# Where the expert weights are transposed and split: ten experts whole in the first route and split by GpSimd in the attention, six in the second route

**Profile.** How to read it: one execution, slowest core, us unless ns; L and a number is a source line. 1 busy time by engine, 2 the same in 40 slices (tenths; PEclk the granted TensorE clock), 3 DMA queues, 4 the chain that set the end, 5 groups by cost and what they waited for, 6 DMA issues and landing times. The chain is left out here.

```text
span 2976.7 us, 38007 instructions
## 1 busy us (share of the span) xinstructions
PE 2351.9 (79%) x11549; PEld 1600.6 (54%) x11550; DVE 1554.3 (52%) x2180; ACT 1264.6 (42%) x2058; POOL 1000.8 (34%) x730
## 2 busy tenths in 40 slices
PE   4767676654899992589999989654549999999996
PEld 2222222353899991233333332353349999999996
DVE  6999999733555555267676767343312222222221
ACT  4665654222555450266566665222312233332222
POOL 3789886220000003313122220027213333333332
PEclk7999998755899995799999999755569999999998
DMA  5031120349665544333222231419967777767644
GB/s 201 1 120 50 64 114 0 115 179 352 232 220 199 190 169 124 113 96 94 86 81 90 65 94 38 157 61 365 371 215 200 200 198 180 183 169 199 140 80 104
DMA packets 198075, 439.73 MB, mean 148 GB/s; under 512 B 24790, under 2 KB 62690, under 8 KB 191768
## 3 DMA queue, kind: packets, MB, share of 16 engines
q1 hardware_dynamic: 166104, 367.27, 36.0%
q0 software_dynamic: 31872, 71.26, 11.1%
HBM read 288.46 MB, written 154.09 MB: 149 GB/s over the span
## 5 line engine op out<-in xcount | busy, mean ns | idle before, releaser
L2019 PE MATMUL PS<-W,xh 128*128 x1792 | 456.1, 327 | 18.1 <-SPq L1962 18.1
L1663 DVE TENSOR_REDUCE mx<-PS 128x1 f32<-128x512 f32 x512 | 338.5, 687 | 188.0 <-PE PS L1471 187.7
L361 PE MATMUL PS<-hC,ident 128*128 128x512 f32 x512 | 276.9, 670 | 137.0 <-DVE hC L580 137.0
L1590 ACT ACTIVATE PT<-PS 128x512 f32<-128x512 f32 x512 | 292.3, 596 | 161.9 <-PE PS L1480 158.2
L1978 POOL DMA_INDIRECT Y<-ob,slots x112 | 177.0, 1581 | 461.5 <-ACT ob L2088 353.9
L2019 PEld LDWEIGHTS PS<-W,xh 128*128 128x128 f32 x1792 | 314.2, 188 | 18.5 <-issue 18.5
L254 POOL TENSOR_TENSOR dB<-Bt,du 128x1024 f32<-128x1024 f32 x128 | 300.2, 2360 | 68.2 <-DVE PS L573 66.4
L573 DVE TENSOR_TENSOR_SCAN PS<-PS,dB 128x1024 f32<-128x1024 f32 x128 | 293.8, 2295 | 27.5 <-ACT PS L486 13.2
L2019 PE MATMUL PS<-W,xl 128*128 x896 | 287.6, 321 | 0.0
L361 PEld LDWEIGHTS PS<-hC,ident 128*128 128x128 f32 x512 | 96.2, 205 | 302.4 <-DVE hC L580 223.3
L2088 ACT ACTIVATE ob<-PS,slots 128x512 f32<-128x512 f32 x112 | 77.2, 689 | 414.0 <-DMA Y<-ob,slots 211.5
(11 more groups left out here) (299 smaller groups left out, 4854.4 us busy)
## 6 DMA issues: line engine op xcount, KB each, us to landing
WX<-turnedt SPq DMA_DIRECT2D x16, 4352.0 KB, 15.1
W<-WX SPq DMA_DIRECT2D x272, 256.0 KB
w<-in_L_ffn_w_dram SPq DMA_DIRECT2D x64, 1024.0 KB, 7.3
HK<-parts SPq DMA_DIRECT2D x192, 128.0 KB, 1.8
kqT<-HK SPq DMA_DIRECT2D x128, 192.0 KB
Bt<-BCD SPq DMA_DIRECT2D x16, 1024.0 KB, 6.6
Ct<-BCD SPq DMA_DIRECT2D x16, 1024.0 KB, 4.6
rawdt<-in_L_ffn_w_down_dram SPq DMA_DIRECT2D x16, 704.0 KB, 17.5
```

Of the source, the lines that this page charges most:

```text
L361: last = pe.matmul(PS[:, YB, :], ident[:, :], hC[:, g % 2, j, :], start=False, stop=(r % CB == CB - 1 and j == NP2 - 1))
L1590: act.activation(a.PT[:, n % PSLOT, t, :], PS[:, 2 + u % 2, :], ACT.Exp, scale=float(HD) ** -0.5).then_inc(s.P, 1)
L1663: dve.tensor_reduce(mx[:, g % 2, t, n % GH:n % GH + 1], PS[:, u % 2, :], AX.X, ALU.max).then_inc(s.mx, 1)
L2019: last = pe.matmul(PS[:, 1 + 2 * (u % 2) + x, 0:F1], a[:, u % 2, c, :], weight(slot, at + (x * DC + c) * F1, F1), start=(c == 0 and n == 0 ...
```

**Timings so far.**

| | us |
|---|---|
| device time, median of 3 (2983.81 to 2984.85) | 2983.89 |
| the profiled execution: its own time | 2978.28 |
| the profiled execution: span of the profile | 2976.7 |
| PE busy | 2351.9 (79%) |
| DVE busy | 1554.3 (52%) |
| ACT busy | 1264.6 (42%) |
| POOL busy | 1000.8 (34%) |

**Computes.**

```python
def _L1_xattn_ref(x, ctx, pos_map, ctx_pos_map, Wq, Wkv, Wout, bout):    # x (4, 512, 512), ctx (4, 512, 256), 32 heads of 16
    ...
    q = apply_axial_rope(q, pos_map)
    k = apply_axial_rope(k, ctx_pos_map)
    scale = 1.0 / np.sqrt(HEAD_DIM).astype(np.float32)
    logits = jnp.einsum('bqhd,bkhd->bhqk', q, k) * scale
    ...
def _moe_forward(x, gate_w, w_gate, w_up, w_down):    # E = 16 experts, MOE_D = 352, d = 512, K = 6
    b, s, d = x.shape
    T = b * s
    h = x.reshape(T, d)
    logits = h @ gate_w.T
    scores = jax.nn.softmax(logits.astype(jnp.float32), axis=-1)
    topk_w, topk_idx = jax.lax.top_k(scores, K)
    cw = jnp.zeros((T, E), jnp.float32)
    cw = cw.at[jnp.arange(T)[:, None], topk_idx].add(topk_w)
    y = jnp.zeros((T, d), x.dtype)
    for e in range(E):
        g = h @ w_gate[e].T
        u = h @ w_up[e].T
        out = jax.nn.silu(g) * u @ w_down[e].T
        y = y + cw[:, e:e + 1].astype(x.dtype) * out
```

**Modification.** The first route now turns ten experts, 0 to 9. It does so whole: TensorE transposes, ScalarE copies the float32 result, and a store of 17 KB for each partition goes to a new DRAM tensor WR; VectorE has no part in it. TensorE turns the first pair before the matmuls that count the tokens, the others behind them. The low and high parts of these ten experts are made in the attention, in 80 pieces of 544 columns. For each, SyncE loads a piece from WR, GpSimd copies it as the high part and subtracts it in place for the low part, and SyncE stores both to WX, with three buffers for each part. The pieces have ticks: one for each of 15 heads in the first three batches, and two for each head from head 96 on, 82 ticks in all. At tick w SyncE loads piece w (behind the stores of piece w - 3, which tick w - 1 issued) and stores piece w - 2. GpSimd's loop over chunks of the rotations is put in order of steps, so that the pieces can stand between. The second route turns six experts, 10 to 15, as before. The order of parts in WX is changed so that both high parts stand together.

```diff
 WALL = 2 * WG + 2 * WD
-GUH, GUL, DNH, DNL = 0, WG, 2 * WG, 2 * WG + WD
-TURNED = 6
+WRAW = WG + WD
+GUH, DNH, GUL, DNL = 0, WG, WRAW, WRAW + WG
+TURNED = 10
 TURNS = 2 * DC + len(FC)
...
     def pool_set(pool):
-        pool.memset(turned[:, :, DNH:WALL].bitcast(F32), 0.0).then_inc(s_set, 1)
+        for at in (DNH, DNL):
+            pool.memset(turned[:, :, at + 2 * D:at + 3 * D].bitcast(F32), 0.0).then_inc(s_set, 1)
...
-            act.wait_ge(s_set, 1)
+            act.wait_ge(s_set, 2)
...
+def whole_turner(k, sb, sem, name, e0, e1, banks):
...
+    raw = sb(f"raw{name}", [P, 2, 2, len(FC), D])
+    rawd = sb(f"rawd{name}", [P, 2, DC, F1])
+    turned = sb(f"turned{name}", [P, 2, WRAW])
...
+        def store(i, u):
+            e = i * 2 + (e0 + u)
+            sp.wait_ge(s_copy, i * (2 * TURNS) + ((u + 1) * TURNS + 2))
+            sp.dma_start(k.WR[bass.ds(e, 1)].rearrange("o p n -> p (o n)"), turned[:, u]).then_inc(s_store[u], 16)
+
+        with sp.Fori(0, PAIRS - 1, 1) as i:
+            for u in range(2):
+                store(i, u)
+                load(sp, i * 2 + (e0 + u + 2), u)
+        for u in range(2):
+            store(PAIRS - 1, u)
+        for u in range(2):
+            sp.wait_ge(s_store[u], 16 * PAIRS + 16)
...
+    def scalar(act):
+        act.wait_ge(s_set, 1)
+        act.sem_inc(s_copy, 2)
+        for u in range(2):
+            act.sem_inc(s_store[u], 16)
+        with act.Fori(0, PAIRS, 1) as i:
+            for u in range(2):
+                act.wait_ge(s_store[u], i * 16 + 16)
+                for g in range(TURNS):
+                    act.wait_ge(s_wT, i * (2 * TURNS) + (u * TURNS + g + 1))
+                    f = g - 2 * DC
+                    m, n, at = (P, F1, g * F1) if f < 0 else (FC[f], D, WG + f * D)
+                    act.activation(turned[0:m, u, at:at + n], PS[0:m, banks[(u * TURNS + g) % 2], 0:n], ACT.Copy).then_inc(s_copy, 1)
+
+    def tensor(pe, i0, i1):
+        def pair(i):
+            for u in range(2):
+                pe.wait_ge(s_raw[u], i * 80 + 80)
+                for g in range(TURNS):
+                    n = u * TURNS + g
+                    pe.wait_ge(s_copy, i * (2 * TURNS) + (n + 1))
+                    bank = PS[:, banks[n % 2], :]
+                    if g < 2 * DC:
+                        for f, m in enumerate(FC):
+                            last = pe.transpose(bank[:, f * P:f * P + m], raw[0:m, u, g // DC, f, (g % DC) * P:(g % DC + 1) * P], ident[0:m, 0:m])
+                    else:
+                        f = g - 2 * DC
+                        for c in range(DC):
+                            last = pe.transpose(bank[0:FC[f], c * P:(c + 1) * P], rawd[:, u, c, f * P:f * P + FC[f]], ident[:, :])
+                    last.then_inc(s_wT, 1)
+
...
-    turner = expert_turner(k, sb, sem, "t0", 0, TURNED, (4, 5))
+    turner = whole_turner(k, sb, sem, "t0", 0, TURNED, (4, 5))
...
-        turner.scalar(act, 0, turner.pairs)
+        turner.scalar(act)
...
     def _(pe):
         tensor(pe)
+        turner.tensor(pe, 0, 1)
         pe.wait_ge(s.hot, 1)
         h = hot[:, :, :].rearrange("p t e -> p (t e)")
         pe.matmul(PS[:, 3, 0:T * E], k.tri[:, :], h, start=True, stop=True)
         pe.matmul(PS[:, 3, T * E:2 * T * E], k.ones[:, :], h, start=True, stop=True).then_inc(s.cnt, 1)
-        turner.tensor(pe, 0, turner.pairs)
+        turner.tensor(pe, 1, turner.pairs)
...
-        turner.vector(dve, 0, turner.pairs)
...
+        k.WR = nc.dram_tensor("WR", [TURNED, P, WRAW], F32).ap()
...
+SPLIT = 544
+NSPLIT = TURNED * WRAW // SPLIT
+
+
+def split_ticks():
+
+    return [(n, 0) for n in range(HEADS - NH) if 4 <= n % NH < 19] + [(n, t) for n in range(HEADS - NH, HEADS + 2) for t in (0, 2)][0:NSPLIT + 2 - 45]
...
+    low, high = sb("low3", [P, 3, SPLIT]), sb("high3", [P, 3, SPLIT], F32R)
...
+        def load_weights(w):
+            if w >= 3:
+                sp.wait_ge(s.ws[w % 3], 32 * (w // 3))
+            e, at = w * SPLIT // WRAW, w * SPLIT % WRAW
+            sp.dma_start(low[:, w % 3, :], k.WR[e, :, at:at + SPLIT]).then_inc(s.wl[w % 3], 16)
+
+        def store_weights(w):
+            e, at = w * SPLIT // WRAW, w * SPLIT % WRAW
+            sp.wait_ge(s.wh, w + 1)
+            sp.wait_ge(s.wd, w + 1)
+            sp.dma_start(k.WX[e, :, at:at + SPLIT], high[:, w % 3, :].bitcast(F32)).then_inc(s.ws[w % 3], 16)
+            sp.dma_start(k.WX[e, :, WRAW + at:WRAW + at + SPLIT], low[:, w % 3, :]).then_inc(s.ws[w % 3], 16)
...
             if 0 <= n + KS - 1 < HEADS:
                 load_head(n + KS - 1)
+            for t in (0, 2):
+                if (n, t) in ticks:
+                    tick = ticks.index((n, t))
+                    if tick < NSPLIT:
+                        load_weights(tick)
+                    if 2 <= tick < NSPLIT + 2:
+                        store_weights(tick - 2)
+        for r in range(3):
+            sp.wait_ge(s.ws[r], 32 * len(range(r, NSPLIT, 3)))
 
     @block.gpsimd
...
+        def split_weights(w):
+            pool.wait_ge(s.wl[w % 3], 16 * (w // 3 + 1))
+            pool.tensor_copy(high[:, w % 3, :], low[:, w % 3, :]).then_inc(s.wh, 1)
+            pool.wait_ge(s.wh, w + 1)
+            pool.tensor_tensor(low[:, w % 3, :], low[:, w % 3, :], high[:, w % 3, :].bitcast(F32), ALU.subtract).then_inc(s.wd, 1)
+
+        for step in range(TB * FIRST, TB * LAST):
+            for kind, *x in finished(step - 11):
+                if kind == "y":
+                    low_part(x[0])
+            for kind, *x in finished(step - 8):
+                if kind == "y":
+                    without_high(x[0])
+            for kind, *x in finished(step - 2):
+                if kind == "y":
+                    rotated(x[0])
+            if (step // TB, step % TB) in ticks:
+                tick = ticks.index((step // TB, step % TB))
+                if 1 <= tick < NSPLIT + 1:
+                    split_weights(tick - 1)
```

More of the change, by code:

```diff
@@ L830, in expert_turner, with load, sync_first, sync_rest @@
     return t
+def whole_turner(k, sb, sem, name, e0, e1, banks):
+    PS, ident = k.PS, k.ident
+    LAST = FC[-1]
+    PAIRS = (e1 - e0) // 2
+    raw = sb(f"raw{name}", [P, 2, 2, len(FC), D])
+    rawd = sb(f"rawd{name}", [P, 2, DC, F1])
+    turned = sb(f"turned{name}", [P, 2, WRAW])
+    s_wT, s_copy, s_set = sem(f"s_wT{name}"), sem(f"s_wcopy{name}"), sem(f"s_wset{name}")
+    s_raw, s_store = [sem(f"s_raw{name}{r}") for r in range(2)], [sem(f"s_store{name}{r}") for r in range(2)]
+    def load(sp, e, u):
+        for x, weight in enumerate(("L1_ffn_w_gate", "L1_ffn_w_up")):
+            w = k.ins[weight][bass.ds(e, 1)]
+            sp.dma_start(raw[:, u, x, 0:2, :], w[:, 0:2 * P, :].rearrange("o (c p) d -> p (o c) d", p=P)).then_inc(s_raw[u], 16)
+            sp.dma_start(raw[0:LAST, u, x, 2, :], w[:, 2 * P:F1, :].rearrange("o p d -> p (o d)")).then_inc(s_raw[u], 16)
+        w = k.ins["L1_ffn_w_down"][bass.ds(e, 1)]
+        sp.dma_start(rawd[:, u], w.rearrange("o (c p) f -> p (o c) f", p=P)).then_inc(s_raw[u], 16)
+    def sync_first(sp):
+        for u in range(2):
+            load(sp, e0 + u, u)
+    def sync_rest(sp):
+        def store(i, u):
[10 more added lines that the diff above has]
+            sp.wait_ge(s_store[u], 16 * PAIRS + 16)
+    def pool_set(pool):
+        pool.memset(turned[:, :, WG + 2 * D:WRAW], 0.0).then_inc(s_set, 1)
+    def scalar(act):
[13 more added lines that the diff above has]
+        def pair(i):
+            for u in range(2):
+                pe.wait_ge(s_raw[u], i * 80 + 80)
[11 more added lines that the diff above has]
+                    last.then_inc(s_wT, 1)
+        if i1 == i0 + 1:
+            pair(i0)
+        else:
+            with pe.Fori(i0, i1, 1) as i:
+                pair(i)
+    t = Shared()
+    t.sync_first, t.sync_rest, t.pool_set, t.scalar, t.tensor, t.pairs = sync_first, sync_rest, pool_set, scalar, tensor, PAIRS
+    return t
@@ L1337, in attention @@
     plan = attention_plan()
+    ticks = split_ticks()
     parts = sb("parts", [P, 2, 3, S], a.BF)
@@ L1351, in attention @@
     s.O, s.OE, s.OT, s.OO, s.aT, s.atE, s.op, s.bo, s.res, s.ch = (sem(f"s3b_{n}") for n in ("O", "OE", "OT", "OO", "aT", "atE", "op", "bo", "res", "ch"))
+    s.wl, s.ws = [sem(f"s3b_wl{r}") for r in range(3)], [sem(f"s3b_ws{r}") for r in range(3)]
+    s.wh, s.wd = sem("s3b_wh"), sem("s3b_wd")
     s.kq, s.m = [sem(f"s3b_kq{r}") for r in range(KS)], [sem(f"s3b_m{r}") for r in range(2)]
@@ L1427, in _, with rotated @@
                 load_head(n + KS - 1)
+            for t in (0, 2):
[7 more added lines that the diff above has]
+            sp.wait_ge(s.ws[r], 32 * len(range(r, NSPLIT, 3)))
     @block.gpsimd
     def _(pool):
-        for c in range(NY * B):
+        def rotated(c):
             y, other = yt[:, c % 2, :], ysw[:, c % 2, :]
@@ L1438, in _, with without_high, low_part @@
             pool.tensor_tensor(y, y, other, ALU.add).then_inc(s.y, 1)
+        def without_high(c):
```

(3 more changed lines are left out.)

**After the run.** Change in run time: +0.97%.

| | us |
|---|---|
| before, median | 2983.85 |
| after, median (3008.71 to 3013.58) | 3011.25 |
| ratio, with its 95% interval | 1.0097 (1.0085 to 1.0109) |
| span of the profile, before and after | 2976.7 and 3007.1 |

What follows compares the result with a forecast made beforehand. Each of three stages has its own limit: the list in the second route, store bytes in the first, SyncE's queue in the attention. 2984 - 62 - 3 + 73 = 2992 us, range 2938 to 3012 us.

Steps and rivals of the forecast that it cites:

- The mechanism that I named: Attention from head 96: SyncE's single queue waits for store landings, the maxima's move sits behind, so SyncE's pace becomes TensorE's.
- the term for the weight pieces in the attention: Attention, 18.5 heads from head 96 on: 159 us and 3 for the last move, against 89 us; about 73 us more.
- the first route: Ten experts at 11.7 us cost 117 us against six at 106; first pair about 12 us earlier; 3 us off.
- the new order of GpSimd's loop: GpSimd in the attention: the prediction said only that GpSimd has room and gave the order no term.
- The rival: Attention: the pieces' bytes and GpSimd's work slow it wherever they stand; theory 2 of the follow-up runs, no chance given.
- The size of a tick: SyncE's queue from head 96: landing about 2.9 us, with three issues a tick about 3.6 us; 8.6 us per head.
- One tick per head: Attention before head 96: the prediction's sum has no term for these ticks.
- The second route: Four experts fewer end the turner 70 us earlier; GpSimd's list scatters then set the end: gain 62 us.
- The named way to the other side: Attention: stores land in 2 us or less, only some 10 to 20 us are paid, time about 2935 us.

**Why the prediction was right on the side and wrong on the size.**

I forecast 2992 us, 8 us slower; it became 3011 us, 27 us slower. The mechanism that I named is the one that the runs showed. What failed are sizes in the sum: the term for the weight pieces in the attention was +73 us, and they cost 100 us; the first route was -3 us and came out at +7.7 us; and the new order of GpSimd's loop, a gain of 19 us, was put at nothing. Each term by itself:

**The main cause: SyncE's one queue holds TensorE.** A tick is one turn of the queue at a weight piece: one load, and the two stores of an earlier piece. The prediction said that behind head 96 SyncE would stand in each of two ticks per head for the landing of the last stores, that the move of the row maxima stood behind it in the same queue, and that TensorE's second pass would go at SyncE's pace. That is what made the kernel slower: the five groups of four heads with doubled ticks took 176.3 us instead of 90.7 us, +85.6 us, and in that stretch TensorE waited 70.9 us in five waits for this one small transfer. With the same pieces at the same places issued from GpSimd's queue instead, and stored one tick earlier, these groups took 104.6 us and the kernel 2941.8 us, 69 us less. The earlier store by itself, left in SyncE's queue, brought about 18 of these 69 us. The rival, that the bytes or GpSimd's work were too dense, is left with at most 15 us: the same five groups take 89.5 us with GpSimd's new loop order and no pieces. The granted clock fell as well in these groups (0.53 to 0.90 in windows of 20 us, 1.00 before), but SyncE's ticks alone fill the stretch: 37 of them at 4.8 us from load to load make about 176 us.

**The size of a tick (failed, small).** I reckoned 3.6 us for a tick, from a landing of about 2.9 us read off loads of 256 KB, and 8.6 us for a head: two ticks, the head's load and a share of the maxima's move, one after the other. The second store of a tick lands in 3.7 us, and a tick took 4.6 us (median from load to load). The head's load and the move should not have been added: they are issued while the landing is waited for, and ticks with the head's load between took 4.5 us, those with both 4.8 us. So a tick was 1.0 us too short, 1.4 us a head were counted that cost almost nothing, and a head came to 9.2 us, or 9.5 us in the mean with the stores of rotation chunks. The term was +73 us and these groups alone cost 85.6 us. The issues of the kernel after between 1740 and 1920 us, with their size and the median from issue to landing, and then those of the run with the pieces in GpSimd's queue:

```profile
WX<-high SPq DMA_DIRECT2D x37, 272.0 KB, 3.4
WX<-low SPq DMA_DIRECT2D x37, 272.0 KB, 3.7
low<-WR SPq DMA_DIRECT2D x35, 272.0 KB, 3.1
```

```profile
WX<-high POOLq DMA_DIRECT2D x36, 272.0 KB, 2.4
WX<-low POOLq DMA_DIRECT2D x36, 272.0 KB, 3.1
low<-WR POOLq DMA_DIRECT2D x35, 272.0 KB, 3.5
```

The Trainium skill, DMA: Bandwidth & Descriptors, section Anatomy of one DMA, says of a DMA issued by GpSimd that it has a fixed cost of about 2 us, most of it the target memory's receipt of the write, and that HBM is the heaviest target. The traces agree in size, as 272 KB took 2.4 to 3.5 us from GpSimd's queue, but there the loads into the core's memory took longest, not the stores to DRAM. Neither the queue nor the direction decides it alone: with SyncE storing each piece a tick earlier, its stores landed in 2.3 and 2.8 us and its loads in 3.5 us, where in the kernel after they took 3.4 and 3.7 us and 3.1 us. So a landing should be read off the same transfers in the same order, and I had read mine off a row of loads alone.

**One tick per head costs too (left out).** I priced the first 45 ticks, one to a head, at nothing. A tick is 4.6 us long, as long as a head of 4.5 us and longer than the shortest. Against the kernel with only GpSimd's new loop order, the first 24 groups took 460.5 us instead of 450.9 us: +9.6 us. Two groups of short heads, 14.3 us each without pieces, took 18.9 and 20.0 us and make up all of it. With all ticks one to a head the kernel still took 2949.6 us, where I had expected 2925 us by the same oversight. In the kernel after, the tail from the last group with doubled ticks to the end of the stage cost 4 us more as well.

**GpSimd's loop order (left out, the other way).** The prediction said that GpSimd had room and priced the reordering of its loop at nothing. Alone it made the kernel 18.6 us faster (ratio 0.9932, 0.9916 to 0.9949): the next chunk of rotations no longer waits for the end of the last, and ScalarE's waits in making them fell from 32.8 to 12.4 us. All of the pieces' cost in the attention is therefore 100 us: the 81.2 us by which the attention grew, and 19.0 us of gain hidden in it (the attention took 681.4 us with the new order alone, 700.4 us before).

**The second route (right, 3 us off).** I forecast 62 us less, with the list of tokens as the new end. It became 59.1 us less, with the list as the end; the scatters needed 9.5 us from the last issue to the barrier, where the forecast had room for 4.6, and the list was begun 1.9 us sooner in the stage.

**The first route (failed).** I forecast 3 us less and it became 7.7 us more. (The same stretch varies by about 3 us between profiles of kernels that do not differ there.) The first store went out 14.7 us earlier, where I had 12, but the ten stores then took 117.2 us from the first to the last, where I had 105. The second store of the early pair followed after 6.2 us. The first two experts behind that pair took 17.1 and 19.5 us, in the stretch in which GpSimd's 4 MB of scattered rows share the transfers, and the others 12.4 us instead of 11.7. Two windows of 20 us of the kernel after, whose last two columns are the busy share and the rate (GB/s) of the transfers:

```profile
650.00:670.00 20.00, 8.23 (x36) 6.22 (x36) 0.00 (x0) 5.53 (x12) 5.84 (x6) 0.57 1.04 396
690.00:710.00 20.00, 10.88 (x60) 7.66 (x58) 0.00 (x0) 8.99 (x19) 0.00 (x0) 0.84 1.04 338
```

The transfers are busy without a gap, but at 338 GB/s in the steady part, where my estimate took over the 376 GB/s of the kernel before (6.6 MB in 17.6 us). What lowers the rate stays open: that reads and writes of about equal size go slower than those with twice as much to write was not tested.

**The sum.** +7.7 + 81.2 - 59.1 + 0.6 = +30.4 us between the two profiles. The errors partly cancelled: 27 us too little for the pieces (73 against 100), 11 us too little for the first route and 3 for the second, against 19 us of gain not foreseen. That the attention's growth of 81.2 us lies near the forecast 73 us is luck of the same kind.

**The named way to the other side** was that stores land in 2 us or less. They did not: 3.4 and 3.7 us in the median. With each piece stored a tick earlier they landed in 2.3 and 2.8 us, near that condition, and the kernel was still 0.35% slower than before, as SyncE then waited 125.6 us for splits instead.

**What stays open.** With ticks one to a head and each store a tick earlier (2933.7 us), about 30 us of the pieces' cost remain, and with the pieces in GpSimd's queue about 35 us. In the one SyncE still waits 96.7 us for splits, in the other ScalarE waits 42.9 us for rotations from GpSimd (12.4 us without pieces). Whether these waits are the whole of the rest was not isolated.

**What to carry to other kernels.**

An engine with a low busy share can still be full: SyncE computes nothing, and its queue set the pace. Where a queue carries a small urgent transfer, add up what one round of that queue costs (issues, and each landing it stands for) and compare it with the period of the engine that waits; an issue that fits into a landing that is waited for anyway adds nothing to the round. Keep bulk work with landings to wait for in another queue. A loop that is only put in another order to make room is a change of its own: time it alone, as here it hid 19 us of gain in a change that lost 27.

**What the runs showed of the hardware.**

At the same size, 544 columns of float32 for 128 partitions, GpSimd's copy to the matmul's format took 0.64 us and its subtraction of two operands 1.34 us, in place, with no change in VectorE's maxima (687 ns each in the mean of all 512, before and after):

```profile
L1576 POOL CAST high<-low x80: 632/636/824, 1304.9 to 1909.4; 128x544 fp32r<-128x544 f32 x80
L1578 POOL TENSOR_TENSOR low<-low,high x80: 1327/1336/1745, 1305.6 to 1910.1; 128x544 f32<-128x544 f32 x80
```

These are one tile's instructions in the kernel after (min, median and max in ns). And a DMA issued by GpSimd cost that engine only 0.54 to 0.56 us here, not the 0.74 us that larger transfers had cost it in the kernel before:

```profile
L1564 POOL DMA_DIRECT2D WX<-high x80 | 45.0, 563 | 47.6 <-POOL low L1571 44.5 <-issue 3.1
```

The second number is the mean in ns, in the run with the pieces in GpSimd's queue.
